# Queries and keys of a linear-attention phase: three-part bf16 products replaced by fp32 products from 32-row strips, issued three at a time

### Which function is being tuned?

```python
q = (x @ wq_w.T + wq_b).reshape(b, s, h, d)        # x: layer-normalised tokens, 32 channels
k = (x @ wk_w.T + wk_b).reshape(b, s, h, d)        # 16 heads x 32 = 512 features
v = (x @ wv_w.T + wv_b).reshape(b, s, h, d)
q = jax.nn.elu(q) + 1.0
k = jax.nn.elu(k) + 1.0
...
kv_cos = jnp.einsum('bshx,bshz->bhxz', k_cos, v)
kv_sin = jnp.einsum('bshx,bshz->bhxz', k_sin, v)
qkv = jnp.einsum('bshx,bhxz->bshz', q_cos, kv_cos) + jnp.einsum('bshx,bhxz->bshz', q_sin, kv_sin)
```

### Which lines change?

The bf16 parts, `xsa`, `xsb`, `wsa`, `wsb` and their transfers go. The weights `wkq` stay fp32. Since the normalised channels sum to zero, the setup subtracts the last channel's weight row from all others and puts the bias (with the +1 of elu + 1) into the last row; `lxk` holds the tokens with the last channel of each group replaced by 1. A key or query unit is then one fp32 matmul that contracts over one 32-row strip. The key units are ordered so that neighbours lie on different strips, and three units at a time form one step, on all engines. The table of step weights is set anew.

```diff
+KEY_BATCHES = [range(a, min(a + 3, KEYS)) for a in range(0, KEYS, 3)]
+QUERY_BATCHES = [range(a, min(a + 3, BLOCKS)) for a in range(0, BLOCKS, 3)]
+KF_SLOTS = 7
...
-    steps += [("parts", j) for j in range(2)] + [("turn",)]
-    steps += [("key", k) for k in range(KEYS + 2)]
+    steps.append(("turn",))
+    steps += [("key", b) for b in range(len(KEY_BATCHES) + 1)]
...
-        steps += [("query", j, u) for u in range(BLOCKS + 2)]
+        steps += [("query", j, b) for b in range(len(QUERY_BATCHES) + 1)]
...
-          "scores11": 4, "tail": 0.98, "proj": 2.8, "hidden": 8, "ffn": 2.55}
-WORK_L = {"center": 2, "norm": 1.68, "scale": 0.59, "parts": 2, "turn": 4, "key": 1.56, "state": 3.5, "query0": 1.2, "query1": 0.85,
-          "denom": 4, "rparts": 3, "spread0": 1, "spread1": 1, "mix": 4, "gate": 2.5, "expert0": 1, "expert1": 1, "out": 2, "store": 4.2}
+          "scores10": 5.6, "scores11": 4, "tail": 0.98, "proj": 3.1, "hidden": 8, "ffn": 2.3}
+WORK_L = {"center": 2, "norm": 1.85, "scale": 0.74, "turn": 4, "key": 4.2, "state": 3.5, "query0": 3.0, "query1": 2.4,
+          "denom": 4, "rparts": 4.6, "spread0": 1, "spread1": 1, "mix": 3.6, "gate": 2.5, "expert0": 1, "expert1": 1,
+          "out": 2, "store": 4.2}
...
-                sp.wait_ge(split_ready, nth(n, 2, 1))
-                for g in range(GROUPS):
-                    for to, slot, part in SPLIT_SLOTS:
-                        dst = xsa if to == "a" else xsb
-                        sp.dma_start(dst[32 * slot:32 * slot + 32, g, :], lxparts[32 * g:32 * g + 32, part, :]).then_inc(split_placed[g], 16)
...
-                        mm(bank[0:TILE, :], xsa[:, g, c * TILE:(c + 1) * TILE], wsa[:, 0, :], stop=False)
-                        mm(bank[0:TILE, :], xsb[:, g, c * TILE:(c + 1) * TILE], wsb[:, 0, :], start=False).then_inc(l_fill(("zk", k)), 1)
+                        for k in KEY_BATCHES[s[1]]:
+                            r, c = slice(32 * (k % GROUPS), 32 * (k % GROUPS) + 32), k // GROUPS
+                            bank = l_claim(pe, n, ("zk", k))
+                            mm(bank[0:TILE, :], lxk[r, c * TILE:(c + 1) * TILE], wkq[r, 0, :]).then_inc(l_fill(("zk", k)), 1)
...
-                        mm(bank[:, 0:HALF], wsa[:, 1, features], xsa[:, g, tokens], stop=False)
-                        mm(bank[:, 0:HALF], wsb[:, 1, features], xsb[:, g, tokens], start=False).then_inc(l_fill(("zq", j, u)), 1)
+                        for u in QUERY_BATCHES[b]:
+                            c, r = u // GROUPS, slice(32 * (u % GROUPS), 32 * (u % GROUPS) + 32)
+                            bank = l_claim(pe, n, ("zq", j, u))
+                            mm(bank[:, 0:HALF], wkq[r, 1, c * 128:(c + 1) * 128], lxk[r, j * HALF:(j + 1) * HALF])\
+                                .then_inc(l_fill(("zq", j, u)), 1)
...
-                    V.tensor_copy(high, lxh[:, tokens]).then_inc(split_step, 1)
-                    V.tensor_tensor(rest, lxh[:, tokens], high, ALU.subtract).then_inc(split_step, 1)
-                    V.tensor_copy(middle, rest).then_inc(split_step, 1)
-                    V.tensor_tensor(low, rest, middle, ALU.subtract).then_inc(split_ready, 1)
...
+                        xk = lxk[:, j * HALF:(j + 1) * HALF]
+                        V.tensor_tensor(xk, bank[:, 0:HALF], lrs[:, j, :], ALU.mult).then_inc(scaled, 1)
+                        dve.wait_ge(scaled, nth(n, 2, j))
+                        V.tensor_scalar(xk, xk, other_ch[:, :], last_ch[:, :], ALU.mult, ALU.add).then_inc(lxh_ready, 1)
```

More of the change, by code:

```diff
@@ L61, with key_pairs, query_chunks @@
 GATE_ROWS = PARTS * GROUPS * EXPERTS
+KEY_BATCHES = [range(a, min(a + 3, KEYS)) for a in range(0, KEYS, 3)]
+QUERY_BATCHES = [range(a, min(a + 3, BLOCKS)) for a in range(0, BLOCKS, 3)]
+KF_SLOTS = 7
+def key_pairs(b):
+    done = (lambda n: min(3 * n, KEYS) // 2)
+    return range(done(b - 1), done(b)) if b > 0 else range(0)
+def query_chunks(b):
+    done = (lambda n: min(3 * n, BLOCKS) // GROUPS)
+    return range(done(b - 1), done(b)) if b > 0 else range(0)
 class Columns:
@@ L230, in linear_fills @@
         elif s[0] == "key":
-            if s[1] < KEYS:
-                f.append((ROTA[s[1] % 3], ("zk", s[1])))
-            if s[1] == 3:
+            if s[1] < len(KEY_BATCHES):
+                f += [(ROTA[k % 3], ("zk", k)) for k in KEY_BATCHES[s[1]]]
+            if 0 in key_pairs(s[1]):
                 f.append((2, ("g",)))
@@ L237, in linear_fills @@
         elif s[0] == "query":
[L238 to L241, removed]
+            _, j, b = s
+            if b < len(QUERY_BATCHES):
+                f += [(ROTA[u % 3], ("zq", j, u)) for u in QUERY_BATCHES[b]]
+            if 0 in query_chunks(b):
                 f.append((2, ("d", j)))
@@ L349, in build @@
         lxh = sb("lxh", [128, QTOK])
+        lxk = sb("lxk", [128, QTOK])
         xs = sb("xs", [TILE, KEYS, 2, CH])
         ex = sb("ex", [128, 3, BANK])
-        kf = sb("kf", [TILE, 4, FEAT])
+        kf = sb("kf", [TILE, KF_SLOTS, FEAT])
         gs = sb("gs", [128, FEAT])
@@ L356, in build @@
         qf = sb("qf", [128, BLOCKS, HALF])
[L357 to L361, removed]
+        rparts = sb("rparts", [128, 2, HALF], BF16)
+        ra, rb = rparts[:, 0, :], rparts[:, 1, :]
         dt_, rd = lrs[:, 0, :], lrs[:, 1, :]
@@ L377, in build @@
         bias = sb("bias", [128, 2, 6])
-        wsa = sb("wsa", [128, 2, FEAT], BF16)
-        wsb = sb("wsb", [96, 2, FEAT], BF16)
+        wkq = sb("wkq", [128, 2, FEAT])
+        last_ch = sb("last_ch", [128, 1])
+        other_ch = sb("other_ch", [128, 1])
         headsel = sb("headsel", [128, BLOCKS * 128], BF16)
@@ L389, in raw @@
             return scratch[:, a - W_KEPT:a - W_KEPT + n]
-        bias_raw = scratch[0:96, 0:2 * FEAT].rearrange("p (k f) -> p k f", k=2)
+        bias_raw = scratch[:, 0:2 * FEAT].rearrange("p (k f) -> p k f", k=2)
         w_raw = scratch[:, 2 * FEAT:4 * FEAT].rearrange("p (k f) -> p k f", k=2)
@@ L394, in build @@
         expsel_raw = scratch[0:GATE_ROWS, raw_w + BLOCKS * 128:raw_w + raw_c]
-        bias_parts = xsa[0:96, :, :].rearrange("p g n -> p (g n)")[:, 0:2 * FEAT].rearrange("p (k f) -> p k f", k=2)
+        fold_w = sb("fold_w", [128, 128])
+        fold_b = sb("fold_b", [128, 128])
         ubd = sb("ubd", [128, LHEADS, 66])
@@ L413, in build @@
         yt_ready, xl_updated = sem("yt_ready"), sem("xl_updated")
-        setup_step, bias_placed = sem("setup_step"), sem("bias_placed")
-        split_step, split_ready = sem("split_step"), sem("split_ready")
-        split_placed = [sem(f"split_placed{g}") for g in range(GROUPS)]
+        setup_step, scaled = sem("setup_step"), sem("scaled")
         rsplit_step, rsplit_ready = sem("rsplit_step"), sem("rsplit_ready")
@@ L587, in _ @@
             sp.dma_start(xin[:, :, :], x_tok[1]).then_inc(x_loaded, 16)
-            sp.wait_ge(bias_placed, 16 * PARTS)
+            sp.wait_ge(setup_dve, 4)
             for i in range(1, IMAGES - 1):
@@ L622, in _ @@
                           raw("lwd")[r:r + 32, c * CH:(c + 1) * CH])
+            for k in range(2):
+                mm(wbank[k][:, :], fold_w[:, :], w_raw[:, k, :], stop=False)
+                last = mm(wbank[k][:, :], fold_b[:, :], bias_raw[:, k, :], start=False)
             last.then_inc(setup_pe, 1)
             pe.wait_ge(setup_dve, 4)
-            pe.wait_ge(bias_placed, 16 * PARTS)
             ident = C("ident")
@@ L785, in linear @@
                         for k, c in enumerate(range(4 * half, min(4 * half + 4, TILES))):
-                            last = nc.tensor.transpose(bank[0:TILE, k * 128:(k + 1) * 128], lxh[:, c * TILE:(c + 1) * TILE], ident)
+                            last = nc.tensor.transpose(bank[0:TILE, k * 128:(k + 1) * 128], lxk[:, c * TILE:(c + 1) * TILE], ident)
                         last.then_inc(l_fill(("turn", half)), 1)
                 elif kind == "key":
[L789 to L795, removed]
-                        mm(bank[0:TILE, :], xsa[:, g, c * TILE:(c + 1) * TILE], wsa[:, 0, :], stop=False)
-                        mm(bank[0:TILE, :], xsb[:, g, c * TILE:(c + 1) * TILE], wsb[:, 0, :], start=False).then_inc(l_fill(("zk", k)), 1)
@@ L803, in linear @@
+                    for p in key_pairs(s[1]):
+                        bank = l_claim(pe, n, ("g",)) if p == 0 else lbank[lplace[("g",)][0]]
+                        if p == 0:
                             pe.wait_ge(xs_ready, nth(n, 2, 1))
-                        pe.wait_ge(k_ready, nth(n, KEYS, k + 1))
+                        pe.wait_ge(k_ready, nth(n, KEYS, 2 * p + 1))
                         for odd in range(2):
-                            g, c = (k + odd) // TILES, (k + odd) % TILES
-                            last = mm(bank[64 * odd:64 * odd + 64, :], xs[:, c * GROUPS + g, :, :].rearrange("p i d -> p (i d)"), kf[:, (k + odd) % 4, :],
-                                      start=k == 0, stop=k == KEYS - 2)
@@ L809, in linear @@
-                        if k == KEYS - 2:
```

(81 more changed lines are left out.)

5 lines of the change are left out of this document (1 added, 4 removed).

### What did one profiled run look like?

The page is one execution under the profiler, slowest core; times in us unless marked ns, Lnnn a source line. Parts: engine busy times, 40 slices in busy tenths (PEclk is TensorE's granted clock), DMA queues, the critical chain, the costliest instruction groups (busy, mean ns, idle before and its releaser), DMA issues.

```text
span 7292.1 us, 137264 instructions
## 1 busy us (share of the span) xinstructions
PE 6427.0 (88%) x57524; PEld 3298.9 (45%) x57524; DVE 4765.2 (65%) x9656; ACT 3717.2 (51%) x7105; POOL 414.4 (6%) x164
## 2 busy tenths in 40 slices
PE   6988889888899888998888998889988899888897
PEld 4444444444444444444444444444444444444442
DVE  4666666666666666666666666666666666666665
ACT  3555455555445554455545555445555455554453
POOL 0000000000000000000000000000000000000000
PEclk9999999999999999999999999999999999999998
DMA  1000000000000000000000000000000000000000
GB/s 44 8 21 21 21 14 16 13 21 21 19 13 12 21 21 21 15 9 20 21 21 14 17 12 21 21 21 10 12 21 21 21 15 13 16 21 21 14 15 20
DMA packets 93089, 131.08 MB, mean 18 GB/s; under 512 B 22080, under 2 KB 75456, under 8 KB 91968
## 3 DMA queue, kind: packets, MB, share of 16 engines
q1 hardware_dynamic: 92480, 122.30, 6.6%
HBM read 19.45 MB, written 12.85 MB: 4 GB/s over the span
## 4 chain that ended last, share of the span: by engine, by line
PE 67%; DVE 23%; ACT 6%; issue 2%; SPq 1%; DMA 1%; DVEq 0%; ACTq 0%
PE lbank L605 35%; PE wbank L605 27%; PE wbank L715 5%; DVE vbd L1157 3%; DVE qf L1249 2%; DVE pr L1170 2%; DVE mx L1168 2%; DVE lrs L1202 2%; DVE qf L1259 1%; ACT ex L1000 1%; DVE xh L1140 1%; SPq L572 1%; ACT rs L946 1%; ACT rs L948 1%; ACT xw L935 1%
## 5 line engine op out<-in xcount | busy, mean ns | idle before, releaser
L605 PE MATMUL wbank<-kbd,qs 128*49 128x196 f32 x8192 | 936.4, 348 | 74.1 <-DVE pr L1170 74.1
L963 ACT ACTIVATE pts<-wbank 98x392 f32<-98x392 f32 x1024 | 505.9, 494 | 862.2 <-PE wbank L715 857.9
L993 ACT ACTIVATE ex<-lbank,cst 112x512 f32<-112x512 f32 x896 | 585.0, 684 | 555.3 <-PE lbank L605 554.9
L1259 DVE TENSOR_TENSOR qf<-qf,lbank 128x392 f32<-128x392 f32 x1024 | 536.1, 558 | 445.9 <-PE lbank L605 433.5
L1235 DVE SCALAR_TENSOR_TENSOR kf<-ex,lbank 112x512 f32<-112x512 f32 x896 | 590.2, 684 | 361.7 <-ACT ex L993 356.3
L1042 POOL TENSOR_TENSOR kbd<-ks,cst 128x1568 f32<-128x1568 f32 x128 | 361.7, 2836 | 6608.3 <-DVE ks L1149 6608.3
L1000 ACT ACTIVATE ex<-lbank,cst 128x392 f32<-128x392 f32 x1024 | 558.0, 585 | 349.6 <-PE lbank L605 345.5
L960 ACT ACTIVATE pr<-pr 113x392 f32<-113x392 f32 x1024 | 537.7, 525 | 372.5 <-DVE pr L1170 371.7
L605 PEld LDWEIGHTS wbank<-kbd,qs 128*49 128x49 f32 x8192 | 477.4, 127 | 549.6 <-issue 327.9
L1249 DVE SCALAR_TENSOR_TENSOR qf<-ex,lbank 128x392 f32<-128x392 f32 x1024 | 537.4, 558 | 285.8 <-ACT ex L1000 275.0
L1168 DVE TENSOR_REDUCE mx<-wbank 113x8 f32<-113x392 f32 x1024 | 574.7, 561 | 211.7 <-PE wbank L605 193.4
(11 more groups left out here) (160 smaller groups left out, 9300.5 us busy)
## 6 DMA issues: line engine op xcount, KB each, us to landing
qf<-lxh SPq DMA_DIRECT2D x512, 98.0 KB, 2.2
xsa<-lxparts SPq DMA_DIRECT2D x512, 49.0 KB, 1.9
xin<-x_dram SPq DMA_DIRECT2D x32, 392.0 KB, 4.6
xsb<-lxparts SPq DMA_DIRECT2D x256, 49.0 KB, 1.9
out_dram<-yo SPq DMA_DIRECT2D x32, 392.0 KB, 3.2
qf<-weights_dram SPq DMA_DIRECT2D x1, 1600.0 KB, 10.4
qf<-consts_dram SPq DMA_DIRECT2D x1, 1536.0 KB, 13.6
cst<-consts_dram SPq DMA_DIRECT2D x1, 1434.0 KB, 10.4
```

The lines of the kernel that those rows point to most:

```text
L605: return nc.tensor.matmul(dst, lhsT, rhs, start=start, stop=stop)
L963: nc.scalar.activation(pts[:, (u - 2) % PTS_SLOTS, :, :, :].rearrange("p a b (m q) -> p (a b) m q", m=2), bank[0:2 * WTOK, :].rearrange("p ...
L993: nc.scalar.activation(ex[0:TILE, s[1] % 3, :], bank[0:TILE, :], ACT.Exp, bias=C("minus1", TILE)).then_inc(e_ready, 1)
L1259: V.tensor_tensor(qf[:, u, :], qf[:, u, :], bank[:, 0:HALF], ALU.mult).then_inc(qn_ready, 1)
```

### How fast was the old version?

| | before |
|---|---|
| median of 3 runs | 7307.7 us (7297.58 to 7316.55) |
| profiled execution, its own time | 7293.88 us |
| its span | 7292.1 us |
| TensorE (PE) busy | 6427.0 us, 88% |
| weight loads (PEld) busy | 3298.9 us, 45% |
| VectorE (DVE) busy | 4765.2 us, 65% |
| ScalarE (ACT) busy | 3717.2 us, 51% |
| granted TensorE clock, mean | 0.984 of full speed |

### What was expected?

TensorE was taken to bound the kernel, looping with VectorE in the key stage. Wider loop, transfers and VectorE savings less queue hold-ups gave about 10 us per image, 310 us over 31 images: 7000 us, range 6830 to 7230.

### What happened to the run time?

The kernel now needs 2.2% less time.

| | before | after |
|---|---|---|
| median, four runs each on the same chip | 7309.82 us (7297.58 to 7316.55) | 7144.41 us (7134.15 to 7152.93) |
| ratio to before | 1 | 0.9777, 95% interval 0.9759 to 0.9794 |
| span of the profiled execution | 7292.1 us | 7151.1 us |
| TensorE (PE) busy | 6427.0 us | 6457.0 us |
| TensorE without any matmul under way (span less busy) | 865.1 us | 694.1 us |

What follows compares the result with a forecast made beforehand.

Steps and rivals of the forecast that it cites:

- wider loop: Key stage: three keys and one and a half score units in 4.3 us instead of 5.0, some 6 us saved over nine batches.
- waiting for transfers: Split's transfers into the bf16 tiles: removing them saves TensorE 2.58 us of waiting for the last one.
- 3 us of VectorE: Token split on VectorE: dropping it saves about 3 us after the new pass over the tokens is paid.
- held-up queues: Mainly query stage: three units in a row block the in-order queue when a bank is not free, costing 2 us.
- TensorE's relief by the strips: Key and query units: three overlapping fp32 strips leave TensorE 4 to 8 us less per image.
- an overlap of 2.4 to 3: Key and query matmuls: three strips side by side were assumed to overlap 2.4 to 3 times.
- The setup row: Setup: 32 records from rotating 32-row strips took 1.93 us together, 60 ns each, taken as evidence of overlap.
- The way to the slower side: Key and query units: fp32 strips don't overlap, adding 22 us per image, about 7650 us; slower by over 0.3% given 0.13.

### Why the prediction held in its time and missed in its parts

Measured were 7144 us (0.9777 of before); forecast were 7000 us, with 6830 to 7230 as the range. The direction and the range hold, the gain of 165 us is about half of the forecast 310 us. The forecast summed up, per merged image, 6 us from a wider loop in the key stage, 2.6 us of waiting for transfers and 3 us of VectorE, less 2 us for held-up queues. Measured were 5.5 us from VectorE's split, nothing clear of noise from the transfers, 1.2 us from batches and order together, and 1.8 us lost by the strips. That the total stayed inside the range is in part luck: the split brought more than its term, and the other terms less.

**The main cause of the gain** is that VectorE no longer splits the tokens into bf16 parts. The kernel before with the split and its transfers left out, and nothing else changed, took 7127.6 us, 181 us less than before; with the transfers alone left out it took 7298.5 us, the same as before within the interval. So VectorE's four operations on each half image are worth 171 us, 5.5 us an image. They are short (0.35 to 0.57 us), but one of them lasted 3.07 us in every merged image, always the one that began while GpSimd expanded the window's keys, and they stood ahead of the window's keys and values in VectorE's queue. The prediction priced them at 3 us beyond the new pass over the tokens, near their usual lengths alone, though the kernel before already had that subtraction at a mean of 1781 ns, where the same shape takes 567 elsewhere. Without the split TensorE's waits for the window's keys (54.5 us), for its normalised tokens `xh` (102.5 to 62.2 us) and for `xs` (23.7 to 0.7 us) go or shrink, 118 us together. The first of these, 1.76 us in each of 31 images, is shorter than the 2.5 us by which the drawn-out subtraction is late; how the rest of the 171 us divides between it and the other operations was not measured. The strips' part in the gain is that they make the split needless: the kernels without it that were timed computed from fixed data.

**The transfers** were put at 2.58 us of direct wait, with 3 us of VectorE beside it. The two together, 5.6 us, came close to the measured 5.8 (181 us over 31 images) by luck; the parts did not. Taking the transfers away alone brought nothing: TensorE's wait for them, 66.6 us, only moved to the next results that VectorE owed (the window's `pr`, 74.1 to 106.3 us, and `xs`, 0 to 23.7 us). A wait in the list is worth its time only if nothing else is late by as much.

**TensorE's relief by the strips, 4 to 8 us per image, is a step that failed.** The overlap that it was built on is there: with all units put on one strip the kernel took 8040.6 us instead of 7144.4, and six records of three key units took 2.82 us instead of 1.12. But it does not quite pay for what fp32 costs more than bf16. The sum counted this relief as the same as the wider loop's and did not add it in full; in place of a relief there is a loss. With two bf16 matmuls per unit in place of the strips, all else as in after, the kernel took 7089.1 us: the strips cost 55 us. Three keys take a mean of 1.22 us as strips against 1.41 as bf16 pairs, three queries 1.28 against 1.19, and the one key and two queries per image that are left over and run alone take 1.04 and 0.85 us against 0.57 and 0.39. The prediction had all 60 units of an image at an overlap of 2.4 to 3, 15 to 19 us of TensorE; they take 26.5 us. In the mean the overlap is 2.3 for keys (2.76 us on one strip to 1.22) and 1.7 for queries (2.17 to 1.28). Three queries take 0.93 us when all three banks are free at once, but with three banks for three units VectorE often frees them one at a time (1.88 us then). The setup row on which the prediction rested, 60 ns for each of 32 records, has matmuls of 32 columns, and a row of those does not show how far 392 or 512 columns overlap. Besides, in the last image's phase, which runs alone, the mean granted clock over 25 us was 0.50 to 0.66 in three of five stretches, against 0.86 to 1.00 with bf16 units; 26 us of the 69 us between the two profiled executions lie there. The page "TensorE: Matmul & The Clock Gate" of the Trainium skill, in "Part 3: Packing small matmuls — row/col tiling", gives 3.07 times for four row tiles of 32; the 2.5 times for three here (2.82 to 1.12 us) is in line with it.

**The wider loop, 6 us per image, is the other step that failed,** a term of the sum that was sized too large. A batch of three keys was to come round in 4.3 us instead of 5.0; two intervals in the trace of after are 4.55 and 4.99 us, with one and two score units of the window in them. The whole key stage went from 42.8 us with 11 score units to 39.7 us with 10, which is 3 us and not 6, with one score unit less in it. Batches and the new order together, with bf16 units and no split, came to 7089.1 us against 7127.6 for single units in the old order: 38 us, 1.2 us per image, the new pass over the tokens (31 us of VectorE in all) already paid. The 2 us that were set against it for held-up queues were of the right kind: TensorE's queue stands before a bank in the middle of a query batch. Their size was not measured by itself.

**What the prediction didn't see is the order.** It has no term for the new table of step weights, which sets how the two phases interleave. The changed kernel with the old weights took 7523.0 us, 379 us more and above before; the kernel before with the new weights took 7869.2 us, 562 us more. Neither order is good in itself. Each fits its own steps, and what a wrong fit costs is more than any other term. In the changed kernel with the old weights TensorE waited 261 us for four results of VectorE (`lxk`, `lxh`, the gates' parts and the reciprocals' parts) for which it waits 46 us with the new ones. The new weights let the changed kernel keep its gain; they were not its source, since leaving out the split gives 181 us in the old order.

**The way to the slower side,** strips that don't overlap, was priced at 22 us per image and 7650 us; with the overlap taken away it was 8040.6 us, 896 us above the changed kernel, or 29 us per image. The price took a key alone at 0.85 us and a query at 0.65, where without overlap they took 0.92 and 0.72 (a third of 2.76 and of 2.17), and it left out the clock, 0.954 in that run against 0.980.

### What carries over to other kernels?

Where several in-order engines share a merged list of steps, first leave the suspected work out, then leave out its waits alone: here a visible wait of 67 us for a transfer was worth nothing, and eight small VectorE operations per image, 3.7 us by their usual lengths and one of them drawn out beside GpSimd, were worth 171 us. Row strips overlap, but compare them with what they replace, and count the free banks: a batch as wide as the banks in rotation gets the full overlap only when all of them are free, and a unit left over from the batches gets none. Leave a step out before you price it by its length: an operation that is short elsewhere can be long where it stands. After any change of step lengths, retune the order and time the change with both orders; the same edit was 2.2% faster with one and 3% slower with the other.

### What did the runs show of the hardware?

- A VectorE subtraction with both inputs in SBUF that starts while GpSimd runs a tensor operation lasts 3.07 us instead of 0.57, in each of 31 images; in the kernel before with the new weights a cast from SBUF to SBUF did the same, 2.67 us instead of 0.36, in each of 31 as well. Eight `vbd` operations, which read PSUM, took 2.15 us together with GpSimd's expansion beside them and 2.15 us without. The page "SBUF — State Buffer" of the Trainium skill, in "Who interferes with whom", has a VectorE instruction with two SBUF inputs contend with a GpSimd instruction that reads SBUF, and a VectorE instruction with at most one SBUF input, outside the modes that use both ports, not contend. The trace agrees: the subtraction ends 0.43 us after GpSimd's 2.87 us do, so it got through next to nothing beside them, and the operations that read PSUM were not drawn out.
- A wait that TensorE's list shows for a transfer was worth nothing: with 66.6 us of it removed, the kernel took 7298.5 us against 7307.0.
- Three fp32 matmuls from three 32-row strips take as long as one (0.93 against 0.92 us for 392 columns); six records of 512 columns take 1.12 us on three strips and 2.82 us on one.
- In the last image, which runs alone, the granted clock with strip units was 0.66, 0.89, 0.50, 0.84 and 0.60 over five 25 us stretches, TensorE busy for 19 to 23 us of each. With full-height bf16 units at the same place it was 0.86, 1.00, 0.93 and 0.86, TensorE busy for 18 to 23 us. Both began with TensorE idle for 2.6 us. In the merged images, where strips alternate with full-height window matmuls, after keeps a mean near that of before (0.980 and 0.984 over the whole span).
